# FP4 division on GpSimd with another element order, softmax row sums on VectorE, and new engine orders

**Profile.** One profiled execution on the slowest core, in us unless ns is written; L12 is line 12 of the kernel. 1 busy time (PEld: TensorE's weight loads), 2 busy tenths in 40 slices (PEclk: granted clock), 3 DMA queues, 4 the chain that ended last, 5 costly groups with the idle time before them and its releaser, 6 DMA issues.

```text
span 238.7 us, 3071 instructions; the slowest of 8 cores (232.1 to 238.7 us)
## 1 busy us (share of the span) xinstructions
PE 182.0 (76%) x984; PEld 102.5 (43%) x984; DVE 133.2 (56%) x249; ACT 90.0 (38%) x221; POOL 168.9 (71%) x146
## 2 busy tenths in 40 slices
PE   0299954987899722897994993986925959999994
PEld 0279943465655412543442441432403535455451
DVE  0522554889999755856648736286066356031442
ACT  2263034676858533453332323402305141223210
POOL 1436687881174899698999799989999994545600
PEclk9999999799999985599997999795895876888887
DMA  6999999468123412813601433246322336000022
GB/s 125 304 286 221 292 255 207 120 132 176 36 56 88 88 46 58 173 35 88 89 8 38 88 87 89 69 88 142 57 44 53 66 74 118 3 0 0 3 88 88
DMA packets 54080, 24.32 MB, mean 102 GB/s; under 512 B 37296, under 2 KB 52144, under 8 KB 53552
## 3 DMA queue, kind: packets, MB, share of 16 engines
q1 hardware_dynamic: 54064, 24.12, 43.6%
HBM read 14.42 MB, written 1.05 MB: 65 GB/s over the span
## 4 chain that ended last, share of the span: by engine, by line
POOL 40%; PE 29%; issue 13%; DVE 7%; DMA 5%; ACT 4%; SPq 1%; POOLq 0%; DVEq 0%; ACTq 0%
POOL w_word L319 21%; PE ps L695 9%; POOL early L319 9%; PE ps L669 5%; DMA w_raw<-w_all_dram 5%; POOL early L345 4%; PE ps L392 4%; PE ps L644 3%; PE ps L608 2%; PE ps L586 2%; PE ps L627 2%; POOL w_upper L503 2%; POOL w_size L513 2%; ACT probabilities L758 1%; POOL x L537 1%
## 5 line engine op out<-in xcount | busy, mean ns | idle before, releaser
L319 POOL TENSOR_TENSOR w_word<-w_raw,w_inverse 128x1024 f16<-128x1024 f32 (+2 forms) x18 | 79.7, 4426 | 4.1 <-DVE w_inverse L854 3.7
L669 PE MATMUL ps<-wgu,fx_hi 128*128 128x512 f16 (+1 forms) x192 | 59.9, 397 | 0.0
L695 PE MATMUL ps<-wd,projections 128*128 128x512 f16 x132 | 38.3, 452 | 7.4 <-ACT keys L803 4.1
L737 ACT ACTIVATE w_word<-w_word 128x1024 f16<-128x1024 f16 (+2 forms) x18 | 17.7, 986 | 61.2 <-POOL w_word L319 61.2
L669 PE MATMUL ps<-wgu,fx_lo 128*128 128x512 f16 (+1 forms) x96 | 37.4, 390 | 0.0
L319 POOL TENSOR_TENSOR early<-probabilities,h_inverse 128x512 f16<-128x512 f32 (+1 forms) x12 | 28.0, 2336 | 3.4 <-DVE h_inverse L312 3.2
L669 PEld LDWEIGHTS ps<-wgu,fx_hi 128*128 128x128 f16 x192 | 20.5, 107 | 21.2 <-issue 5.3
L695 PEld LDWEIGHTS ps<-wd,projections 128*128 128x128 f16 x132 | 14.5, 111 | 27.6 <-issue 19.8
L392 PE MATMUL ps<-ident,early 128*128 128x128 f32 x60 | 11.8, 327 | 18.9 <-POOL early L345 11.8
L392 PE MATMUL ps<-ident,probabilities 128*128 128x128 f32 x80 | 13.8, 309 | 15.6 <-ACT probabilities L713 11.2
L846 DVE TENSOR_REDUCE w_peak<-w_raw 128x64 f32<-128x1024 f32 (+2 forms) x18 | 20.0, 1110 | 5.7 <-DMA w_raw<-w_all_dram 4.0
(11 more groups left out here) (81 smaller groups left out, 283.2 us busy)
## 6 DMA issues: line engine op xcount, KB each, us to landing
w_raw<-w_all_dram SPq DMA_DIRECT2D x30, 256.0 KB, 3.9
projections<-proj_dram SPq DMA_DIRECT2D x2, 1024.0 KB, 10.9
early<-proj_dram SPq DMA_DIRECT2D x2, 1024.0 KB, 10.0
x<-x_dram SPq DMA_DIRECT2D x2, 512.0 KB, 6.5
out_dram<-xn SPq DMA_DIRECT2D x4, 256.0 KB, 2.0
w_raw<-w_all_dram SPq DMA_DIRECT2D x4, 192.0 KB, 3.0
context<-ctx_t_dram SPq DMA_DIRECT2D x1, 256.0 KB, 9.8
context<-mask_dram SPq DMA_DIRECT2D x1, 256.0 KB, 11.3
```

What stands on the lines that cost most here:

```text
L319: nc.gpsimd.tensor_tensor(by_place(qu["word"][:, k % 2], n), blocked(src, n), per_block(qu["inverse"][:, k % DEPTH], n), ALU.mult).then_in ...
L669: last = nc.tensor.matmul(ps[:, bank, 0:n * P], a[:, t, c, :], wgu[:, side, u0:u0 + n, part, c], start=(c == 0 and first), stop=(c == DC - ...
L695: last = nc.tensor.matmul(down_bank(i), a[:, t, u0 + u, :], units[:, :, part, u], start=(u == 0 and a is ht_hi and part == 0), stop=(u == ...
L737: nc.scalar.activation(word, word, ACT.Copy, scale=GRID / UNIT).then_inc(wqu["coded"], 1)
```

**Starting point.**

- time, median of three runs: 241.97 us (241.8 to 242.09)
- the profiled execution's own time: 240.45 us
- its span on the slowest core (the eight: 232.1 to 238.7): 238.7 us
- PE busy: 182.0 us (76%), 984 matmuls
- GpSimd (POOL) busy: 168.9 us (71%), 146 instructions
- VectorE (DVE) busy: 133.2 us (56%), 249 instructions
- ScalarE (ACT) busy: 90.0 us (38%), 221 instructions
- chain that ended last, by engine: POOL 40%, PE 29%, issue 13%, DVE 7%, DMA 5%, ACT 4%
- HBM: read 14.42 MB, written 1.05 MB

**Reference program.**

```python
def fp4_quant_dequant(x):
    xb = x.reshape(shape[:-1] + (shape[-1] // 16, 16))
    scale = jnp.maximum(jnp.max(jnp.abs(xb), axis=-1, keepdims=True) / 6.0, 1e-12)
    xn = xb / scale
    idx = jnp.searchsorted(_MID, jnp.abs(xn))
    return (_GRID[idx] * jnp.sign(xn) * scale).reshape(shape)

def fp4_linear(x, w):
    return jnp.einsum('bsk,nk->bsn', fp4_quant_dequant(x), fp4_quant_dequant(w))

x = x + tanh(g_xattn) * xattn(layernorm(x), ctx, ctx, mask, w_q, w_k, w_v, w_o)  # softmax(q k / sqrt(32)) v
xf = layernorm(x)
h = silu(fp4_linear(xf, w_gate)) * fp4_linear(xf, w_up)
x = x + tanh(g_ffn) * fp4_linear(h, w_down)
```

**Modification.** GpSimd's `divide` walks the same elements in another order. Before, it ran over groups, blocks, and the four places within the group, so that it read the f32 source contiguously and wrote the words with a step of a sixteenth of the tile. Now it runs over groups, places and blocks: it writes the words contiguously, reads the source with a step of four elements, and reads the inverses one after the other. It does so for weights, x and h. `SUMMED` becomes 4, so that the row sums of all four tiles are VectorE reductions and ScalarE's exponentials have no accumulator output. The order strings of all five engines are new; they hold the same stages, as often as before.

```diff
@@ -73,52 +73,51 @@
 
 
 SP_ORDER = """
-load_x*2 load_wq load load_ctx load_wk load_gates load_mask load*2 load_wv load load_wo load turn load turn load*2 turn load
-turn*2 load turn load*2 turn*2 load turn load turn load*3 turn load turn*7
+load_x*2 load_wq load load_ctx load_wk load_gates load_mask load*2 load_wv load load_wo load turn load turn load*3 turn load
+turn*2 load*2 turn load turn load turn*2 load turn load*2 turn*2 load turn*6
 """
 PE_ORDER = """
-turn_x*3 query turn_x query*2 key query key query key query key query scores query scores turn_p value turn_p*3 scores
-weigh_v scores turn_p*2 scores turn_p*2 turn_inverses scores weigh_v turn_p turn_inverses turn_p project_out turn_p scores
-turn_p project_out turn_p scores weigh_v turn_inverses turn_p project_out turn_p turn_fx turn_p turn_inverses weigh_v
-gate_up project_out turn_fx gate_up*2 turn_fx gate_up*2 turn_fx gate_up*2 turn_h gate_up*2 turn_h gate_up down gate_up down
-gate_up turn_h gate_up*2 down gate_up turn_h gate_up turn_h gate_up down gate_up turn_h gate_up turn_h gate_up down gate_up
-down gate_up turn_h gate_up down turn_h gate_up down turn_h down turn_h down turn_h down*2
+turn_x*3 query turn_x query*2 key query key query key query key query scores query scores value turn_p*3 scores turn_p
+weigh_v turn_p scores turn_inverses turn_p*3 scores*2 project_out turn_p weigh_v turn_p*3 scores turn_inverses project_out
+scores turn_fx turn_p turn_inverses turn_p weigh_v turn_p project_out turn_p turn_inverses weigh_v project_out turn_fx
+gate_up*2 turn_fx gate_up*3 turn_fx gate_up turn_h gate_up*2 turn_h gate_up*3 turn_h gate_up down gate_up turn_h down
+gate_up turn_h gate_up down gate_up down turn_h gate_up*2 turn_h gate_up*2 turn_h gate_up down gate_up down gate_up down
+turn_h gate_up down turn_h down turn_h down turn_h down*2
 """
 ACT_ORDER = """
 x_normal*2 xt_copy x_normal xt_copy x_normal xt_copy q_copy xt_copy w_coarse q_copy w_code q_copy tanh_gates q_copy w_coarse
-q_copy w_code q_copy w_coarse k_copy w_code q_copy w_coarse exps q_copy exps w_code exps v_copy exps p_copy w_coarse p_copy
-w_code exps*2 p_copy exps*2 p_copy inverses_copy exps*2 inverses_copy p_copy exps w_coarse exps w_code p_copy exps
-ffn_normal exps p_copy inverses_copy exps w_coarse x_code w_code exps w_coarse p_copy w_code fx_hi ffn_normal*2
-inverses_copy x_code silu x_code w_coarse fx_hi w_code ffn_normal silu fx_hi x_code h_code w_coarse silu fx_hi w_code h_code
-silu h_hi h_code w_coarse silu h_hi w_coarse w_code w_coarse w_code h_code w_coarse down_copy w_code h_code silu down_copy
-w_coarse w_code w_coarse h_hi silu w_code w_coarse h_code down_copy w_coarse w_code silu h_hi w_code h_hi h_code silu w_code
-h_code down_copy h_hi silu h_hi h_code down_copy h_code silu down_copy h_hi silu h_code down_copy h_hi down_copy h_code
-h_hi*3
+q_copy w_code w_coarse q_copy k_copy w_code q_copy w_coarse exps q_copy w_code exps*2 v_copy p_copy exps p_copy w_coarse
+exps w_code p_copy w_coarse exps inverses_copy exps*2 p_copy exps*4 p_copy*2 ffn_normal inverses_copy x_code exps*2 fx_hi
+inverses_copy exps ffn_normal w_coarse p_copy exps p_copy w_code x_code inverses_copy w_coarse ffn_normal w_coarse w_code
+x_code fx_hi ffn_normal silu w_code fx_hi x_code w_coarse silu w_code h_code silu fx_hi w_code h_code h_hi silu h_code
+w_coarse h_hi w_code silu h_code silu h_hi w_coarse w_code w_coarse down_copy w_code silu h_hi h_code w_coarse h_code
+down_copy w_coarse h_hi w_code silu w_code down_copy h_code w_coarse*2 w_code down_copy h_hi w_code silu h_code w_coarse
+h_hi silu h_hi w_code h_code silu h_code down_copy*2 h_code silu down_copy h_hi down_copy h_hi h_code h_hi*2
 """
 DVE_ORDER = """
-x_stats*2 x_moments*2 x_stats*2 x_moments*2 w_peak w_inverse w_level mask_bias w_hi constants w_peak w_lo w_inverse w_peak
-w_inverse w_level w_hi w_lo w_peak w_level w_inverse maxima*2 sums maxima w_peak maxima sums w_hi w_inverse sums p_copy w_lo
-sums p_copy w_level maxima w_hi maxima w_lo maxima w_level maxima sums p_copy sums*2 inverses w_hi sums maxima p_copy
-attention_out maxima inverses w_lo maxima w_peak maxima w_peak w_inverse w_peak p_copy w_peak attention_out
-attention_residual inverses maxima w_level maxima w_hi p_copy w_lo attention_residual x_scales maxima w_inverse
-attention_out w_peak maxima p_copy x_level w_inverse w_level attention_residual w_hi inverses w_lo p_copy w_level fx_lo w_hi
-x_scales w_lo attention_out x_scales x_level w_peak w_inverse x_level attention_residual fx_lo w_level gated w_hi x_scales
-w_lo h_scales fx_lo x_level w_inverse gated h_level h_scales w_peak fx_lo w_level h_level gated w_hi h_scales w_lo w_peak
-h_lo h_level gated w_inverse h_scales w_inverse w_peak h_lo w_inverse w_level gated w_inverse h_scales h_level w_hi w_peak
-h_level w_peak w_lo w_inverse w_level w_peak w_hi w_inverse w_lo gated w_level h_scales h_lo w_hi w_inverse w_lo w_peak
-w_level h_level w_hi w_inverse w_lo gated w_level h_scales w_hi h_lo w_lo gated w_level h_scales w_hi h_level w_lo h_lo
-w_level h_level w_hi w_lo gated w_level h_lo h_scales w_hi h_lo w_lo gated h_level h_scales h_level gated h_scales h_lo
-h_level h_lo gated h_scales h_level h_lo result h_lo result h_lo result*2
+x_stats*2 x_moments*2 x_stats*2 x_moments*2 w_peak w_inverse mask_bias w_level w_hi constants w_peak w_lo w_inverse w_peak
+w_inverse w_level w_hi w_lo w_peak w_level w_inverse maxima*2 sums maxima w_peak maxima sums w_hi sums p_copy w_inverse
+w_peak maxima p_copy sums maxima inverses w_inverse w_peak maxima w_peak w_inverse maxima w_peak w_inverse p_copy w_inverse
+p_copy attention_out maxima sums maxima sums maxima sums maxima sums attention_residual p_copy inverses sums*3 x_scales
+attention_out p_copy maxima sums maxima x_level inverses sums attention_residual sums maxima fx_lo maxima w_lo sums
+attention_out w_level x_scales sums w_hi inverses p_copy attention_residual p_copy w_lo x_level w_level attention_out w_hi
+x_scales w_lo w_peak attention_residual fx_lo x_level w_inverse w_level x_scales w_hi w_lo gated w_level h_scales w_hi fx_lo
+w_lo x_level w_level h_level gated w_hi h_scales w_lo fx_lo w_level w_peak gated h_lo w_hi h_level h_scales w_lo w_inverse
+w_level gated w_hi h_lo h_scales w_lo h_level w_level w_peak w_hi w_peak w_inverse w_peak h_level h_lo w_inverse w_peak
+gated*2 h_scales w_lo h_scales w_level w_hi w_lo w_inverse h_lo h_level w_inverse h_level w_peak w_level w_peak w_hi gated
+w_lo h_scales w_level h_lo w_hi w_inverse w_lo w_peak w_inverse w_level gated w_hi h_level w_lo h_scales w_level h_lo w_hi
+w_inverse w_lo h_level w_level gated h_lo w_hi h_scales w_lo gated h_scales h_lo w_level h_level w_hi h_level w_lo gated
+h_scales h_level h_lo gated h_scales h_lo h_level result h_lo result h_lo result*2
 """
 POOL_ORDER = """
-x_rstd*2 w_upper w_divide w_fine w_upper w_divide w_fine w_upper w_divide w_fine w_upper w_divide w_fine w_upper w_divide
-w_fine spread_inverses*2 w_upper*2 w_divide w_fine ffn_rstd spread_inverses ffn_rstd x_divide w_upper w_divide w_fine
-x_rescale w_divide ffn_rstd w_fine spread_inverses w_upper x_divide*2 x_rescale w_divide w_fine ffn_rstd w_upper x_rescale
-x_divide h_divide x_rescale w_divide h_divide w_fine h_rescale w_upper h_rescale h_divide h_rescale w_upper w_divide w_upper
-w_divide w_upper h_divide w_divide h_divide add_down h_rescale w_fine w_upper w_fine*2 w_upper w_fine w_divide w_fine
-w_upper add_down w_fine w_divide h_divide h_rescale w_fine w_upper w_divide add_down w_divide h_rescale h_divide w_fine
-w_divide h_divide h_rescale add_down h_rescale h_divide h_rescale h_divide add_down*2 h_rescale h_divide h_rescale add_down
-h_divide add_down h_rescale
+x_rstd*2 w_upper w_divide w_fine w_upper w_divide w_upper w_fine w_divide w_fine w_upper w_divide w_fine w_upper w_divide
+w_fine w_upper spread_inverses w_fine w_upper*3 ffn_rstd spread_inverses x_divide x_rescale spread_inverses ffn_rstd w_fine
+w_divide x_divide spread_inverses ffn_rstd x_rescale w_fine w_divide x_divide w_fine w_upper ffn_rstd x_rescale w_divide
+x_divide w_divide h_divide w_fine x_rescale w_divide h_rescale h_divide w_upper h_rescale h_divide w_divide w_fine h_divide
+h_rescale w_upper w_divide w_upper h_rescale w_fine w_divide w_fine add_down h_divide w_upper h_divide w_upper w_fine
+h_rescale add_down w_divide w_upper h_rescale w_divide h_divide w_fine w_upper w_divide w_upper w_fine w_divide w_fine
+h_rescale h_divide add_down w_fine add_down h_rescale w_divide h_divide*2 h_rescale*2 add_down h_divide add_down h_rescale
+add_down h_divide add_down h_rescale
 """
@@ -220,7 +219,7 @@
 
 
         Z_BANK, PEAK_BANK, X_BANK, O_BANK = 4, 5, 6, 7
-        SUMMED = 2
+        SUMMED = NT
 
 
         ctx_loaded, gate_loaded, mask_loaded = sem("ctx_loaded"), sem("gate_loaded"), sem("mask_loaded")
@@ -280,13 +279,9 @@
 
             return a[:, 0:n].rearrange("p (c b l) -> p c b l", c=BLOCK, l=RUNS)
 
-        def by_place(a, n):
-
```

(7 more changed lines are left out.)

**Forecast.** The prediction took GpSimd, mostly its divisions, to bound the kernel from 80 to 200 us. It summed 242 - 18 (that stretch) - 1 (tail) - 2 (attention, net) = 221 us, 8 times in 10 between 210 and 235.

**Outcome.** Run time went down by 17.6%.

The kernel after takes 199.58 us, the kernel before 241.69 us in the same series of runs: the ratio of the two is 0.8242, 95% interval 0.8203 to 0.8282. The profiled execution took 199.22 us, with a span of 197.3 us on the slowest core. The forecast of 221 us (210 to 235) named the direction and half of the size.

What follows compares the result with a forecast made beforehand.

Steps and rivals of the forecast that it cites:

- GpSimd bounds the FFN stage: From 80 to 200 us GpSimd is busy 110.45 of 120 us, 79.91 in divisions, while PE waits for its output.
- about half of the old division went with its pattern: GpSimd's division takes 4.7 ns a column against 2.3 for its contiguous rescale; scattered writes in runs of four cost the difference.
- the run of four: In GpSimd's old division, writes in runs of four were named with their scattering as the pattern taking about half the time.
- The rival: Stepped read costs as much as scattered write, divisions stay at 4.8 us, sums lengthen attention: about 245 us; slower given 0.10.
- The price of the new division: GpSimd's new division was put between the two rates, at 3.3 ns a column, a saving of 30%.
- the saving in one stretch only: From 80 to 200 us, 0.3 x 79.91 = 24 us of GpSimd's work saved; the tail was counted separately at 1 us.
- The share that reaches the end: From 80 to 200 us, 18 of GpSimd's 24 us counted, since PE's chain of turns and copies stays.
- The cap by PE: From 80 to 200 us PE is busy 88.17 us, so it can give back at most 32 us.
- +1 us on the sums: Between 40 and 80 us VectorE, nearly full, gets eight more sums, 5.5 us of work; counted as +1 us.
- -3 us on the relief of attention: Between 40 and 80 us, freed waits on ScalarE, which loses 6.9 us of accumulator reads, and on the weights: -3 us.

**Why the prediction was right in direction and wrong in size.**

The main cause is the division on GpSimd. Put alone into the kernel before, it took the time from 236.66 to 203.44 us on one chip, 33.2 us. The new orders gave 4.6 us on top (203.44 to 198.88 us, same chip), the move of the sums nothing that shows. The forecast was 221 us, 21 us less; the measured change was 42 us, from 241.69 to 199.58 us.

- **That GpSimd bounds the FFN stage was right.** It was busy 110.45 of 120 us there, 79.91 us of that with divisions. When the division became shorter with nothing else changed, the last weight division ended at 161.4 instead of 190.9 us.

- **That about half of the old division went with its pattern was right.** With the same operation, size and contiguous reads, a write at a step of 64 columns (128 bytes) took 4.81 us and a contiguous one 2.01 us. It is the step of the write alone; the run of four, which the forecast named beside it, costs nothing. The rival, that the stepped read would cost as much as the scattered write did, fell: the stepped read added 0.53 us. The Trainium skill's page "GPSIMD Engine Reference", section "Performance pitfalls for Q7 kernels", says that reads with a step of more than 8 bytes cost about 50% more. Here a step of 16 bytes on one of the two inputs added 22% to the instruction (2.35 to 2.88 us), and the measurement decides. The Trainium skill's page "SBUF — State Buffer" says in its section "Door 1: The DMA port swizzle" that successive accesses to one line of 16 bytes run at full bandwidth and that each crossing to a new line pays. A write step of 8 bytes, which added 0.15 us (2.35 to 2.50 us), nearly agrees, and the write step of 128 bytes, which added 2.80 us (2.01 to 4.81 us), agrees in kind.

- **The price of the new division was set too high.** The forecast took 3.3 ns a column, a saving of 30%. It measured 2879 ns for 1024 columns, 2.8 ns a column, a saving of 40%. Over the 79.91 us of the stretch that is 32 us instead of 24.

- **The step that failed most was to count the saving in one stretch only.** The forecast multiplied its 30% by the 79.91 us of divisions between 80 and 200 us and got 24 us; for attention it counted no gain from the divisions. The divisions took 115.13 us in the whole kernel, and 70.45 us after: 44.7 us less. The 35.2 us outside the stretch were not off the path. With the short division alone, GpSimd's third spread of the softmax inverses came at 69.7 instead of 74.1 us and its last one at 86.7 instead of 95.7 us, without a wait before it in either kernel, and the last output projection ended at 97.7 instead of 106.2 us. So 8.9 us of the gain were there by the last spread. From the last spread to the end of the last weight division the kernel took 74.6 instead of 95.3 us, 20.6 us less, near the 18 us that the forecast had for its stretch.

- **The share that reaches the end came out right by luck.** The forecast let 18 of 24 us through, 0.75, for one stretch and with PE as the reason. Over the whole kernel 33.2 of 44.7 us is 0.74, but the parts differ: 8.9 of 16.4 us (0.54) up to the last spread, where GpSimd also waits for VectorE, and 20.6 of 24.8 us (0.83) from there to the last weight division, where it is nearly full. With the weights' divisions alone shortened, 32 us of GpSimd's work, the cores were about 27 us faster; the other 12.7 us, in x and h, brought about 6.

- **The cap by PE was no fixed number.** The forecast held that PE could give back at most 120 - 88.17 = 32 us. PE's busy time was itself taken at a low clock. With the short division alone the same 984 matmuls kept PE busy for 168.7 instead of 182.0 us.

- **The clock is a side term, and the forecast had none for it.** Behind PE's waits for GpSimd the granted clock fell to 0.5 (88 to 96 us, where PE was busy for 2.0 of 8 us). While GpSimd sets the pace a low clock costs nothing: with filler matmuls in PE's waits of the old kernel, the way from the last spread of the inverses to the last weight division took 90.8 to 91.1 us on all eight cores, whether the clock was 0.81 or 0.96, and without them 91.6 to 92.2 us. Behind the last weight division PE is full, and there it counts: in the kernel before, the rest took 48 us on the two cores at 0.81 and 42 to 43 us on the six at 0.90 to 1.00. In the kernel after, the slowest core runs from 166 us on at 1.00, and a stack of twelve `down` matmuls takes 2.59 instead of 3.15 us. This goes with the gain being 42 us in one series and 37.8 us in another (236.66 to 198.88 us): the kernel before had medians of 241.69 and 236.66 us. But it isn't the last stretch alone. In the profiled execution of the kernel before, whose slowest core took 238.7 us, two cores with 0.90 and 0.94 from 200 to 230 us still took 238.0 and 237.7 us; their clock had been 0.73 from 40 to 60 us, and their last spread came at 100.1 and 100.5 us. Why the same kernel is granted a different clock from chip to chip and core to core stays open.

- **The sums and the orders.** The forecast put +1 us on the sums and -3 us on the relief of attention. The sums cost nothing: with those of tiles 2 and 3 given back to ScalarE the kernel took 198.88 us, with them on VectorE 199.58 us in another series. (VectorE's order string holds `sums` sixteen times instead of eight; all other stages stand in the strings as often as before.) The new orders gave 4.6 us with the short division, and they pay only with it: with the old division back under the new orders the kernel took 239.59 us, 1.3% more than the kernel before. They put level, hi and lo of several weight chunks behind attention, which leaves VectorE room there; that this is what gives the 4.6 us is not shown, as all five orders changed at once.

**What to carry to other kernels.**

When an operation on the limiting engine gets cheaper, sum its work over the whole kernel, not over the stretch where the engine looks full: the same engine's work elsewhere delays other stages in its queue. Landmarks of that engine, the same in both kernels, then show how much of each part came through. On GpSimd, let the write be contiguous and put the step on the read, and time the variants of a pattern side by side in one run: here two or three instances of each agreed within 0.02 us. A PE idle share taken at a low clock understates what PE can give back. Whether the clock matters in a stretch can be read from the cores of one execution, which run the same work at different clocks.

**What the runs showed of the hardware.**

- GpSimd, two inputs, 1024 columns, f16 out of f32: everything contiguous 2.35 us; contiguous with the second input held for runs of four 2.01 us; write step of 8 bytes 2.50 us; read step of 16 bytes 2.88 us; write step of 128 bytes 4.81 us. That the broadcast in short runs is the cheapest was not expected, and its reason is open.
- PE kept busy without a pause does not guarantee the full clock: with filler matmuls in its waits, cores 4 and 5 ran at a granted clock of 0.81 from 84 to 180 us, while core 0, whose PE was busy for 85.4 of those 96 us, had 0.96.
- In a stretch that GpSimd bounds, eight cores of one execution took 90.8 to 91.1 us for the same work at granted clocks of 0.81 to 0.96.
